# Router with stationary weights, top eight from PSUM logits, x loaded first, and another placing of the first head's projections and sums

### What is the reference?

```python
probs = softmax(xf @ router_w + router_b)            # 64 experts
tw, ti = top_k(probs, 8); tw = tw / sum(tw)
routed = sum_e cw_e[:, None] * (silu(xf @ W1_e + B1_e) @ W2_e + B2_e)   # cw_e: tw where e was chosen, else 0
shared = sum of 2 shared experts: silu(xf @ SW1 + SB1) @ SW2 + SB2
g = silu(routed + shared);  s = attention(xn);  x + s * g
```

### What was edited?

The loads of small inputs go from SyncE to ACT's queue, and x is the first on SyncE's. w1 and w2 are loaded and split in two parts (shared experts' 512 columns, routed ones' 2048 = `SH`); POOL makes both halves of three of the four parts, DVE of w1's large part, where ACT made the high halves before. The float16 halves of x are made after the float32 ones. The router keeps its weights stationary and moves x, 512 tokens at a time; ACT adds the bias, PE turns the logits back. DVE takes the eight largest of each row straight from the logits in PSUM, subtracts the largest, marks the eight, and divides by the sum over the eight alone; the softmax's own division is gone. The first head's scales are prepared earlier, and its items are in other mixed blocks.

```diff
-PROJ_BLOCK = (3, 6, 10, 13)
-V_BLOCK = (8, 11, 14, 15)
+PROJ_BLOCK = (1, 5, 9, 13)
+V_BLOCK = (3, 7, 11, 15)
...
-    for B in range(NBR, MIXED):
+    for B in (NBR - 2, *range(NBR + 1, MIXED)):
...
 # SyncE
-            for dst, src in ((wf_sb, wf), (bf_sb, bf), (four_sb, four)):
-                sp.dma_start(dst[:], src).then_inc(ld_four, DMA)
...
-            sp.dma_start(w1_sb[:], w1).then_inc(ld_w1, DMA)
-            sp.dma_start(w2_sb[:], w2).then_inc(ld_w2, DMA)
+            sp.dma_start(w1s_sb[:], w1[:, SH:]).then_inc(ld_w1s, DMA)
+            sp.dma_start(w2s_sb[:], w2[:, SH:]).then_inc(ld_w2s, DMA)
+            sp.dma_start(w2_sb[:], w2[:, 0:SH]).then_inc(ld_w2, DMA)
+            sp.dma_start(w1_sb[:], w1[:, 0:SH]).then_inc(ld_w1, DMA)
...
 # TensorE
+            def route(c):
...
+                dst, t = ps_h[0:E, c % 2, 0, :], slice(c * 512, (c + 1) * 512)
+                mm3(dst, rw_hi[:], rw_lo[:], x_hi[:, t], x_lo[:, t], stop=False)
+                mm(dst, rw_lo[:], x_lo[:, t], start=False, stop=True).then_inc(rt_done, 1)
+            def turn_logits(c):
+                pe.wait_ge(rt_ready, c + 1)
+                for i in range(4 * c, 4 * c + 4):
+                    last = nc.tensor.transpose(ps_h[:, c // 2, 1, (i % 8) * E:(i % 8 + 1) * E], rt_sb[:, i * P:(i + 1) * P],
+                                               eye_sb[0:E, 0:E])
...
-            for i in range(NT):
-                if i % 4 == 0:
-                    pe.wait_ge(x_split, i // 4 + 1)
-                dst = ps_h[:, i // 8, 1, (i % 8) * E:(i % 8 + 1) * E]
-                t = slice(i * P, (i + 1) * P)
-                mm3(dst, x_hi[:, t], x_lo[:, t], rw_hi[:], rw_lo[:], stop=False)
-                last = mm(dst, x_lo[:, t], rw_lo[:], start=False, stop=True)
...
+            route(0)
+            route(1)
+            turn_logits(0)
+            route(2)
+            turn_logits(1)
+            route(3)
+            turn_logits(2)
+            turn_logits(3)
...
-                    if t == NQ - 2:
-                        turn_weights(i)
+                    if t == 1 and i >= 2 or t == 2 and i < 2:
+                        turn_weights((i + 2) % 4)
...
 # ScalarE
+            for c in range(4):
+                act.wait_ge(rt_done, c + 1)
+                nc.scalar.activation(rt_sb[:, c * 512:(c + 1) * 512], ps_h[0:E, c % 2, 0, :], ACT.Identity,
+                                     bias=rb_sb[:, 0:1]).then_inc(rt_ready, 1)
+            act.wait_ge(shifted, 2)
             nc.scalar.activation(prob[:], logit[:], ACT.Exp).then_inc(exps, 1)
...
 # VectorE
+            for b in range(2):
+                dve.wait_ge(logit_ready, 2 * b + 2)
+                for i in range(8 * b, 8 * b + 8):
+                    ins = V.max(top[:, i, :], logits(i))
+                link(ins)
+                t = slice(8 * b, 8 * b + 8)
+                V.tensor_tensor(logit[:, t, :], ps_h[:, b, 1, :].rearrange("p (t e) -> p t e", t=8),
+                                top[:, t, 0:1].to_broadcast([P, 8, E]), ALU.subtract).then_inc(shifted, 1)
+            for c in range(4):
...
+                V.tensor_tensor(xl16[:, t], ps_y[:, t], xh16[:, t], ALU.subtract).then_inc(x16_split, 1)
+            for i in range(NT):
+                ins = V.match_replace(rest[:, i, :], top[:, i, :], logits(i), NEG)
...
+            link(V.scalar_tensor_tensor(out=logit[:], in0=rest[:], scalar=NEG / 2, in1=prob[:], op0=ALU.is_lt, op1=ALU.mult))
+            link(V.tensor_reduce(rstat[:, 3, :], logit[:], AX.X, ALU.add))
...
+            V.tensor_copy(w1_hi[:, 0:SH], w1_sb[:]).then_inc(w1_high, 1)
...
+            V.tensor_tensor(w1_lo[:, 0:SH], w1_sb[:], w1_hi[:, 0:SH].bitcast(F32), ALU.subtract).then_inc(w1_split, 1)
+            dve.wait_ge(ld_ex, DMA)
+            V.tensor_copy(ex[:], ex_in[:]).then_inc(ex_ready, 1)
...
-                if B == 0:
-                    split_weights()
-                if B in (1, 2, 4, 5):
-                    chunk_scale((1, 2, 4, 5).index(B))
+                if B in (0, 2):
+                    chunk_scale(B)
+                    chunk_scale(B + 1)
...
-                if B - 4 in PROJ_BLOCK:
-                    rope_add(PROJ_BLOCK.index(B - 4))
+                if B - 3 in PROJ_BLOCK:
+                    rope_add(PROJ_BLOCK.index(B - 3))
...
 # GpSimd
-            pool.wait_ge(mlp_high, 2)
-            G.tensor_tensor(w2_lo[:], w2_sb[:], w2_hi[:].bitcast(F32), ALU.subtract).then_inc(w2_split, 1)
+            def split(high, low, raw, high_done, count):
+                G.tensor_copy(high, raw).then_inc(high_done, 1)
+                pool.wait_ge(high_done, count)
+                return G.tensor_tensor(low, raw, high.bitcast(F32), ALU.subtract)
```

More of the change, by code:

```diff
@@ L112 @@
 MIXED = 2 * NBR
-PROJ_BLOCK = (3, 6, 10, 13)
-V_BLOCK = (8, 11, 14, 15)
+PROJ_BLOCK = (1, 5, 9, 13)
+V_BLOCK = (3, 7, 11, 15)
+NEG = -3.0e38
+SH = NBR * P
 def pre_blocks():
@@ L138 @@
 MAX0_BLOCK = max(B for B in range(MIXED) if any(it[0] == "max" and it[1] == 0 for it in AT_BLOCK[B]))
-HEAD_DONE = len(head_items())
+HEAD_DONE = PRE.index(("v", NV - 1)) + 1
 RING = len([it for work in AT_BLOCK[:NBR + 9] for it in work])
-assert RING % 6 == 2
+RING += (2 - RING) % 6
+ONE = len([it for work in AT_BLOCK[:8] for it in work])
+assert ONE % 2 == 0
 MOVED = [PRE.index(("proj", c)) + 1 for c in range(4)]
@@ L194, in program @@
         w_lo = sb("w_lo", [P, WCOLS], F16)
+        with ExitStack() as over:
+            ex_in = sb("ex_in", [P, NBR, P], F32, over)
         qm1 = [sb("qm1_0", [P, N], F16)]
@@ L214, in program @@
         rest = sb("rest", [P, NT, E], F32, early)
+        rt_sb = sb("rt_sb", [E, N], F32, early)
         with ExitStack() as over:
+            w1s_sb = sb("w1s_sb", [P, HID - SH], F32, over)
+            w2s_sb = sb("w2s_sb", [P, HID - SH], F32, over)
             xn = sb("xn", [P, NT, D], F32, over)
-            w1_sb = sb("w1_sb", [P, HID], F32, over)
-            w2_sb = sb("w2_sb", [P, HID], F32, over)
-        wqkv_sb = sb("wqkv_sb", [P, 3, H * DH], F32, early)
+            w2_sb = sb("w2_sb", [P, SH], F32, over)
+            w1_sb = sb("w1_sb", [P, SH], F32, over)
         hid_hi = sb("hid_hi", [P, 4, 512], F32R, early)
         hid_lo = sb("hid_lo", [P, 4, 512], F32R, early)
+        wqkv_sb = sb("wqkv_sb", [P, 3, H * DH], F32, early)
         x_hi = sb("x_hi", [P, N], F32R, early)
@@ L231, in program @@
         rw_lo = sb("rw_lo", [P, E], F32R, early)
-        rb_sb = sb("rb_sb", [P, E], F32, early)
+        rb_sb = sb("rb_sb", [E, 1], F32, early)
         top = sb("top", [P, NT, TOPK], F32, early)
@@ L246, in program @@
         sb2_sum = sb("sb2_sum", [P, 1], F32, early)
-        with ExitStack() as over:
-            ex_in = sb("ex_in", [P, NBR, P], F32, over)
         hid = sb("hid", [P, 4, 512], F32, early)
@@ L285, in program @@
         ld_four = sem("ld_four")
-        ld_eye, ld_small, ld_w1, ld_w2, ld_ex = sem("ld_eye"), sem("ld_small"), sem("ld_w1"), sem("ld_w2"), sem("ld_ex")
+        ld_eye, ld_small, ld_ex = sem("ld_eye"), sem("ld_small"), sem("ld_ex")
+        ld_w1s, ld_w2s, ld_w1, ld_w2 = sem("ld_w1s"), sem("ld_w2s"), sem("ld_w1"), sem("ld_w2")
         ld_pos, ld_wqkv = sem("ld_pos"), sem("ld_wqkv")
@@ L290, in program @@
         xn_ready, xt_ready = sem("xn_ready"), sem("xt_ready")
-        x_high, x_split = sem("x_high"), sem("x_split")
+        x_high, x_split, x16_high, x16_split = sem("x_high"), sem("x_split"), sem("x16_high"), sem("x16_split")
         rw_high, rw_split, b2_high, b2_split = sem("rw_high"), sem("rw_split"), sem("b2_high"), sem("b2_split")
-        mlp_high, w1_split, w2_split = sem("mlp_high"), sem("w1_split"), sem("w2_split")
+        w1_high, w2_high, w1_split, w2_split = sem("w1_high"), sem("w2_high"), sem("w1_split"), sem("w2_split")
         ex_ready = sem("ex_ready")
@@ L297, in program @@
         fenc_scaled = sem("fenc_scaled")
+        rt_done, rt_ready = sem("rt_done"), sem("rt_ready")
         logit_ready, shifted, exps = sem("logit_ready"), sem("shifted"), sem("exps")
@@ L323, in aux_bank @@
         def aux_bank(k):
-            if k < 2:
+            if k < ONE:
                 return ps_a[:, 0, :]
@@ L329, in aux_before @@
         def aux_before(k):
-            if k < 4:
-                return (0, 1, 0, 2)[k]
+            if k < ONE + 2:
+                return k if k < ONE else (0, ONE)[k - ONE]
             if k < RING + 3:
@@ L346, in _ @@
                 sp.dma_start(gate[:, 4 * c:4 * c + 4, :], x_v[:, 4 * c:4 * c + 4, :]).then_inc(ld_x[c], DMA)
-            sp.dma_start(eye_sb[:], eye).then_inc(ld_eye, DMA)
-            for dst, src in ((rw_sb, rw), (rb_sb, rb), (b1_sb, b1), (b2_sb, b2), (sb2_sb, sb2)):
-                sp.dma_start(dst[:], src).then_inc(ld_small, DMA)
-            sp.dma_start(w1_sb[:], w1).then_inc(ld_w1, DMA)
-            sp.dma_start(w2_sb[:], w2).then_inc(ld_w2, DMA)
+            sp.dma_start(w1s_sb[:], w1[:, SH:]).then_inc(ld_w1s, DMA)
```

(134 more changed lines are left out.)

### What did one profiled run look like?

How to read it: one execution, slowest core, us unless ns; L and a number is a source line. 1 busy time by engine, 2 the same in 40 slices (tenths; PEclk the granted TensorE clock), 3 DMA queues, 4 the chain that set the end, 5 groups by cost and what they waited for, 6 DMA issues and landing times.

```text
span 1393.9 us, 42019 instructions
## 1 busy us (share of the span) xinstructions
PE 1340.3 (96%) x17459; PEld 886.7 (64%) x17459; DVE 1191.8 (86%) x2142; ACT 1198.9 (86%) x1910; POOL 1148.2 (82%) x1187
## 2 busy tenths in 40 slices
PE   7899899999999999999999999999999999999997
PEld 5687655666665666666666666666666666666665
DVE  6758779798989889998989898989898899989883
ACT  3776569899899989998899999998999899989986
POOL 3776659898898889897989798888988898979866
PEclk9999999999999999999999999999999999999998
DMA  7000202121121202020302021111212020202101
GB/s 260 1 1 19 52 12 50 32 48 35 34 51 26 56 17 68 17 65 11 74 10 69 6 53 32 47 35 30 54 25 58 17 67 17 65 10 72 33 2 32
DMA packets 38797, 57.91 MB, mean 42 GB/s; under 512 B 9232, under 2 KB 20912, under 8 KB 37808
## 3 DMA queue, kind: packets, MB, share of 16 engines
q1 hardware_dynamic: 38608, 55.24, 15.7%
HBM read 12.09 MB, written 1.05 MB: 9 GB/s over the span
## 4 chain that ended last, share of the span: by engine, by line
PE 58%; POOL 15%; ACT 12%; DVE 9%; issue 4%; DMA 1%; SPq 0%; POOLq 0%; ACTq 0%; DVEq 0%
PE ps_s L654 10%; PE ps_a L469 9%; PE ps_s L655 9%; POOL pl L1240 8%; PE ps_o L682 5%; PE ps_o L681 5%; PE ps_o L679 5%; ACT ph L832 5%; ACT pf L840 3%; ACT ps_s L843 3%; DVE max_p L985 2%; PE ps_a L492 2%; POOL turn L1220 2%; POOL swapped L1218 2%; POOL qk_lo L1212 2%
## 5 line engine op out<-in xcount | busy, mean ns | idle before, releaser
L1240 POOL TENSOR_TENSOR pl<-pf,ph 128x512 f16<-128x512 f32 x640 | 730.9, 1159 | 140.8 <-ACT pf L840 136.9
L985 DVE TENSOR_REDUCE max_p<-ps_a 128x1 f32<-128x512 f32 x1024 | 688.6, 682 | 94.1 <-PE ps_a L469 81.8
L832 ACT ACTIVATE ph<-ps_s 128x1024 f16<-128x1024 f32 x512 | 530.0, 1035 | 89.6 <-PE ps_s L655 84.9
L679 PE MATMUL ps_o<-v,ph 128*128 128x65 f16 x4096 | 447.8, 192 | 1.6 <-POOL pl L1240 1.5
L681 PE MATMUL ps_o<-v,ph 128*128 128x64 f16 x4096 | 448.3, 193 | 0.0
L682 PE MATMUL ps_o<-v,pl 128*128 128x65 f16 x4096 | 446.9, 192 | 0.0
L679 PEld LDWEIGHTS ps_o<-v,ph 128*128 128x128 f16 x4096 | 380.5, 96 | 67.6 <-POOL pl L1240 2.2
L681 PEld LDWEIGHTS ps_o<-v,ph 128*128 128x128 f16 x4096 | 376.3, 96 | 69.1 <-issue 0.6
L654 PE MATMUL ps_s<-qm,km 128*128 128x512 f16 x1024 | 388.6, 379 | 11.4 <-DVE pl L1122 8.7
L655 PE MATMUL ps_s<-qm,km 66*128 66x512 f16 x1024 | 390.5, 381 | 0.0
L469 PE MATMUL ps_a<-km,qm 128*128 128x512 f16 x1024 | 389.0, 380 | 1.3 <-DMA qm<-qk_lo 0.5
(11 more groups left out here) (165 smaller groups left out, 1466.0 us busy)
## 6 DMA issues: line engine op xcount, KB each, us to landing
swapped<-turn SPq DMA_DIRECT2D x256, 64.0 KB, 2.1
km<-qk_hi SPq DMA_DIRECT2D x32, 128.0 KB, 2.4
qm<-qk_hi SPq DMA_DIRECT2D x32, 128.0 KB, 2.4
qm<-qk_lo SPq DMA_DIRECT2D x32, 128.0 KB, 2.4
km<-qk_hi SPq DMA_DIRECT2D x64, 64.0 KB, 2.1
qm<-qk_hi SPq DMA_DIRECT2D x16, 256.0 KB, 3.5
km<-qk_lo SPq DMA_DIRECT2D x16, 256.0 KB, 4.1
w_sb<-w SPq DMA_DIRECT2D x2, 1280.0 KB, 7.1
```

Source lines behind the costliest of these rows:

```text
L679: mm(dst[:, 0:OW], ph[:, L % 4, c], v_sb[a][:, kt, 0:OW], start=(kt == 0 and qt == 0), stop=False, skip_group_check=True)
L832: nc.scalar.activation(ph[:, L % 4, :].rearrange("p (i q) -> p i q", i=2), ps_s[:, L % 2, :, :], ACT.Exp, scale=SCALE)\
L985: V.tensor_reduce(max_p[:, U % 2, qt, kc:kc + 1], src, AX.X, ALU.max).then_inc(aux_free, 1)
L1240: G.tensor_tensor(pl[:, L % 4, c], pf[:, n % PF, :], ph[:, L % 4, c], ALU.subtract).then_inc(pl_pool, 1)
```

### How long did it take before?

| | |
|---|---|
| median of 3 runs | 1396.23 us |
| profiled execution's own time | 1395.65 us |
| its span on the core | 1393.9 us |
| busy: PE, PEld, DVE, ACT, POOL | 1340.3, 886.7, 1191.8, 1198.9, 1148.2 us |
| share of the last chain: PE, POOL, ACT, DVE | 58%, 15%, 12%, 9% |

### Did it help?

Change in run time: +0.32%.

The changed kernel takes 1399.82 us (median of 20 runs, 1397.85 to 1402.8) against 1395.46 us before (median of 20 runs, 1393.59 to 1399.29): a ratio of 1.0032, 95% interval 1.0024 to 1.0040. It is slower by 4.4 us, where 1385.7 us was forecast. The profiled execution took 1400.32 us, its span is 1398.5 us.

What follows compares the result with a forecast made beforehand. The prediction took one serial chain in the front, not an engine, as the bound (x, normalisation, router, softmax, first SiLU); -8 there and -2.5 in the mixed blocks made -10.5 us, 1385.7 us, range 1379 to 1391.5.

Steps and rivals of the forecast that it cites:

- 8 us ahead of the shared experts: In the front, from x to the shared experts: the first SiLU comes at 31 us instead of 39.01.
- 2.5 in the mixed blocks: Projections and sums spread over every other block recover 2 to 3 of 4.4 us that PE idles, 140 to 160 us.
- x, issued first, comes 1.4 us sooner: At the kernel's start: x, issued at 2.11 us behind three other loads, comes about 1.4 us sooner if issued first.
- the router starts near 16.5 us: In the front: x's first split is done sooner, so the router starts near 16.5 us instead of 18.93, ending near 27.
- 31 was forecast: End of the front chain: with maxima instead of a reduction, the first SiLU comes at 31 us instead of 39.01.
- The mechanism of the router: Router on PE: 16 matmuls of 512 columns (6.9 us) plus 16 short transposes replace 64 matmuls; 10 us instead of 13.9.
- The shared experts keep their pace: Shared experts' stage, after the first SiLU: pace still set by POOL, 16 tiles of 1.47 us.
- the late split may cost 1 to 2 us: Shared experts' stage: the other w1 split and cast on DVE come late, to about 48 us, perhaps costing 1 to 2 us.
- the combining weights, forecast not to hold the routed blocks: Before the routed experts: the combining weights come about 10 us earlier and don't hold routed work.
- The forecast's own contrary case: Longer DVE queue holds routed experts to 63 us, stalls mixed blocks: about 1397 us; no own chance, within 0.3% had 0.08.
- 55 was forecast: Start of the routed experts: routed work, held until 62.70 + 0.71 us before, would begin near 55 us.
- Attention: The part behind the first 200 of 1394 us: claimed untouched by the change.

### Why was the prediction wrong?

The forecast was 1385.7 us, 10.5 us faster by 8 us ahead of the shared experts and 2.5 in the mixed blocks. The changed kernel took 1399.82 us against 1395.46, 4.4 us slower.

**The main cause: DVE was held while it normalised x, and held again ahead of the combining weights, so the router's gain never reached the routed experts.** The forecast's step that x, issued first, comes 1.4 us sooner and the router starts near 16.5 us failed: the router started at 26.60. The normalised x (xn) was begun at 21.53 us instead of 12.75, because the cast of the router's weights was moved into the middle of the normalisation and waits there for all five small loads. These now go through ACT's queue, which takes 0.5 to 1.1 us to issue each; the last is issued at 5.79 us and shares the DMA engines with the megabytes of weights on SyncE's queue. It landed 12.55 us later, at 18.34; on SyncE's queue ahead of the weights it had taken 3.7 us. The router's own weights needed 6.9 us. I read the new order of loads as x arriving sooner and never asked what arrives later. x itself gained nothing: its first quarter was taken 1.9 us sooner, but DVE was through with the first pass over all of x at 10.30 us instead of 9.93. In the Trainium skill, page "DMA: Bandwidth & Descriptors", section "Issuing engines are not separate DMA queues", transfers of all issuing engines run on the same 16 DMA engines and interleave. This trace agrees, with 12.55 against 3.7 us.

**Under that wait lay a second one.** With the router's weights waited for alone, the kernel still took 1399.37 us: POOL's splits of w1 and w2, moved to 10 to 21 us by the change, held DVE, and its 16 instructions on xn took 8.25 us instead of 4.19. The first of them alone took 4.41 us and ended 0.09 us after POOL's split, where the median of the 16 is 0.33. With POOL also held back until x was normalised it took 1391.87 us, a ratio to before of 0.9965 (0.9951 to 0.9980): xn at 4.19 us again, the first SiLU at 31.73 us, where 31 was forecast. Against the changed kernel that is 8 us (9 by the ratios to before), so that much the two holds cost together, the size of the forecast gain. The forecast put no price on POOL's splits beside DVE's normalisation. The Trainium skill, page "SBUF — State Buffer", section "Who interferes with whom", says that VectorE and GpSimd share one pair of ports, locked for a whole instruction, and that casts, `tensor_scalar` and operations with two SBUF inputs on VectorE can meet it. The traces agree: in the changed kernel a 128x64 cast took 2.13 us instead of 0.18 and ended within 0.1 us of POOL's 4.49 us operation, while DVE's operations that read PSUM kept their 0.69 us beside POOL.

**The mechanism of the router was right, its size about right.** From the first matmul to the last transposes of the logits it took 8.2 us (26.60 to 34.76) where 10 were forecast and 13.9 were needed before; from the first write of xn to the first SiLU it took 17.6 us instead of 26.3. That the first SiLU came so near the forecast 31 us once both holds were gone is in part luck: the router then started at 19.25 us, 2.7 us later than forecast and not before the 18.93 us of the kernel before, and took some 2 us less than forecast.

**"The shared experts keep their pace" and "the late split may cost 1 to 2 us" were wrong by far.** From first SiLU to first routed block it took 31.0 us instead of 26.2. The large split of w1, the cast of the expansion matrix and the b2 split stood on DVE ahead of the copies of the combining weights, and ran beside POOL's low halves: 10.4 us of DVE time, against 5.1 us while POOL idles, and POOL's own instructions went from 1465 to 1829 ns. With this work moved ahead of the logits the stage took 24.6 us and the kernel 1397.04 us, level with before (ratio 0.9995, 0.9985 to 1.0006). So this hold accounts for about as much as the whole measured loss; the combining weights, forecast not to hold the routed blocks, did. Some 1.6 of the 31.0 us go with the clock: with only the places in the later mixed blocks put back, the stage took 29.4 us at full granted clock from 60 to 80 us, where the changed kernel has 0.91. The forecast's own contrary case (a longer DVE queue holds the routed experts to 63 us, 1397 us in all) named this mechanism and gave it too small a size and chance.

**The two repairs don't add as placed.** With POOL's splits behind the normalisation and DVE's ahead of the logits, each meets the other: 1394.24 us, no better than the 1391.87 us of the first repair alone, the first SiLU back at 39.02 us. No run has both gains. An estimate from the two runs that have one each (first SiLU at 31.73 us, then 24.6 us) puts the first routed block near 56.3 us, where 55 was forecast.

**The mixed blocks.** The forecast gain of 2 to 3 us by the new places isn't shown to be theirs. Blocks from the first routed one to the last gate took 2.5 us less than before (128.64 against 131.17), but with the old places put back it was 128.65. The difference lies in the mixed blocks alone, for the 32 routed blocks ahead of them took 56.5 us in every kernel. What saved it, and whether it repeats, stays open; the other kernels with the new places lie between 129.6 and 130.9. Some of that spread goes with the clock: the three at 130.8 to 130.9 us have a granted clock of 0.91 or 0.92 from 140 to 160 us, the two at 129.6 and 129.9, like the changed kernel and the one before, full clock there.

**Attention**, which the forecast left as it was, was 2.3 us longer in this trace. About 1.6 us fall from 252 to 271 us (18.9 us between two of POOL's maxima instead of 17.3), where the granted clock was 0.91 from 240 to 260 us; two of the edited kernels kept the full clock and 17.3 us there, the other four had 0.91 and 18.9 us. What decides it wasn't tried.

### What carries over to other kernels?

Before pricing a chain that is cut short, list what each instruction on it will wait for after the change: a count shared by five loads makes the last of them, here 1 KB of bias, the price of the first. When work is moved to another engine, price it beside what runs on the other engines then, not by its row from a quiet stretch. A short DVE instruction that met a long one of POOL was held until that ended (a scaling 4.41 us instead of 0.33, a cast 2.13 instead of 0.18); beside POOL's low halves DVE's cast of 128x2048 took 2.3 us instead of 1.2, and those went from 1465 to 1829 ns. DVE's sum over 128x1024 kept its 1.22 us there and its operations on PSUM their 0.69. A gain at the front of a kernel is only real when the date of the next stage moves; compare dates of the same events, stage by stage, not busy times.

### What did the runs show that was not expected?

The two engines' operations hold each other in both directions: with POOL's splits behind the normalisation and DVE's ahead of the logits, a cast of 128x2048 that takes 1.22 us alone took 5.57 us beside POOL's split, and that split 6.48 us instead of 4.58. Of two holds that lay one under the other, removing the upper one alone gave 0.5 us; removing both gave 8 us.
